# Cross-attention, self-attention and top-2 experts on one core: four banks for the first keys, new queue orders, and a last stage with two DMA queues and eight gathering buffers

### What does this kernel compute?

```python
x = x + xattn(layernorm(x), ctx, Wq, Wk, Wv, Wo, bo)          # 16 heads of 64, keys and values from ctx
h0 = layernorm(x)
h  = h0 + attention(layernorm(h0, ln1), wq, wk, wv, wo, bo)   # causal, 16 heads of 8
f  = layernorm(h, ln2)
scores = f @ gate_w                                           # 8 experts
topk_scores, topk_idx = top_k(scores, 2); probs = softmax(topk_scores)
out_e = (silu(f @ w1[e]) * (f @ w2[e])) @ w3[e]               # hidden 256
out = x + (h + sum over the two experts of probs * out_e)
```

### Which lines change?

The first four key blocks go to four PSUM banks (ga, px, ob, wo) in place of one, so keys 1 to 3 no longer wait for the block before them to be split. The split of the value weights and the small table ecap move out of the setup, to slots -4 and -1 and slot 4; so does GpSimd's clearing of k_diag, to slot 0. VectorE's copy of the routing base moves to the front of a slot; TensorE's small products in the lent bank (misc, in the bank of the scores) move ahead of the transposes of self-attention; GpSimd's norms of layer 1 move behind the normalising of the probabilities, in two slots. In the last stage ScalarE, and no longer SyncE, reads the expert's number and issues the load of the weights; gathers have eight buffers in place of two, go two per slot once self-attention is over, and have two slots until they are added and two more until the store; and in slots 151 to 157, ahead of the last phase, one tile goes into a slot in place of two (three slots more in all before the last tile).

```diff
...
 RING = 8
+EG_RING = 8
 EO_RING = 4
...
                 continue
-            if len(up_slot) < tile0[p] + tiles_of[p]:
+            waiting = B_END < first_free < UNITS * (NG - 1) + FIRST_TILE_LAST
+            if not waiting and len(up_slot) < tile0[p] + tiles_of[p]:
                 up_slot.append(first_free)
...
         done_at = max(done_at, up_slot[tile0[p] + tiles_of[p] - 1] + 3)
+        turn_no = 0
         for g in gs:
...
                 gather_slot[NB * g + b] = done_at
-                done_at += 1
-    LAST = max(gather_slot.values()) + 3
+                turn_no += 1
+                done_at += 1 if done_at <= B_END or turn_no % 2 == 0 else 0
+    gather_order = sorted(gather_slot.items(), key=lambda item: item[1])
+    LAST = max(gather_slot.values()) + 5

...
         mt_hi = sb("mt_hi", [DE, HEADS, P], F32R)
+        mt_hi0 = nc.sbuf_base - 8 * 1024
         mt_lo = sb("mt_lo", [DE, HEADS, P], F32R)
...
         eo = sb("eo", [P, 2, P])
-        eg = sb("eg", [P, 2, 2, P])

...
         late_wst = [at(f"late_wst{i}", [P, RING // 2, 3, HID], F32, o + 2 * 1024) for i, o in enumerate((g_hi0, g_lo0))]
+        eg = at("eg", [P, EG_RING, 2, P], F32, mt_hi0)
         late_eo = at("late_eo", [P, EO_RING, P], F32, hat_hi0)
...
             return eo_stored[tile_phase[i]][j % 4], 16 * (j // 4 + 1)
+
+        def key_bank(j):
+            return (ga, px, ob, pwo)[j] if j < 4 else ga

...
         R3 = 12
-        gathered, comb0_done, comb_done = [sem(f"gathered{i}") for i in range(2)], sem("comb0_done"), sem("comb_done")
+        gathered, comb0_done, comb_done = [sem(f"gathered{i}") for i in range(EG_RING)], sem("comb0_done"), sem("comb_done")

...
                             sp.wait_ge(scattered[m], 64 * n)
-                e = sp.value_load(tl[0:1, 0, i:i + 1], min_val=0, max_val=EXPERTS - 1)
                 n = sp.value_load(tl[0:1, 1, i:i + 1], min_val=0, max_val=blocks_of[tile_phase[i]] - 1)
...
                 sp.dma_start(rows_of(i), srt[p][bass.ds(n, 1)].rearrange("n p d -> p (n d)")).then_inc(landed(i, "rows")[0], 16)
+                if in_tail[i]:
+                    return
+                e = sp.value_load(tl[0:1, 0, i:i + 1], min_val=0, max_val=EXPERTS - 1)
                 if prior >= 0:
...
             def store_out(s):
-                for n, t in gather_slot.items():
-                    if t + 2 == s:
-                        sp.wait_ge(comb_done, sum(u <= t for u in gather_slot.values()))
+                for k, (n, t) in enumerate(gather_order):
+                    if t + 4 == s:
+                        sp.wait_ge(comb_done, k + 1)
                         sp.dma_start(out_v[n // NB][:, n % NB, :], acc[:, n, :]).then_inc(out_stored, 16)
...
                     pe.wait_ge(wkt_done, 2)
-                else:
-                    pe.wait_ge(gl_done, j)
-                split3(ga[:], mt_hi[:, j % HEADS, :], mt_lo[:, j % HEADS, :], ctx_hi[:, g % 2, :],
+                elif j >= 4:
+                    pe.wait_ge(gl_done, j if j > 4 else 1)
+                split3(key_bank(j)[:], mt_hi[:, j % HEADS, :], mt_lo[:, j % HEADS, :], ctx_hi[:, g % 2, :],
                        ctx_lo[:, g % 2, :]).then_inc(ga_done, 1)
...
                 output_a(s - 2)
+                misc(s)
                 transposes_b(s - 1 - OFF_B, s)
...
                     down(i)
-                misc(s)
                 for i in early_in(up_slot, s):
...
                                    ACT.Copy).then_inc(wqt_done, 1)
-                act.wait_ge(wv_landed, 16)
-                act.activation(wv_hi[:], wv_in[:], ACT.Copy).then_inc(wvh_done, 1)
                 for i in range(4):
...

+            def split_wv():
+                act.wait_ge(wv_landed, 16)
+                act.activation(wv_hi[:], wv_in[:], ACT.Copy).then_inc(wvh_done, 1)
+
             def split_qk():
...
                 act.activation(th[:, i % 2, :], up_bank(i)[:, 0:2 * P], ACT.Tanh, scale=0.5).then_inc(th_done, 1)
+
+            def late_weights(i):
+                p = tile_phase[i]
+                if i == T0:
+                    act.wait_ge(sa_done, NU)
+                if i == tile0[p] or i == T0:
+                    act.wait_ge(list_step, R3 * (p + 1))
+                e = act.value_load(tl[0:1, 0, i:i + 1], min_val=0, max_val=EXPERTS - 1)
+                if i - RING >= T0:
+                    act.wait_ge(dn_done, i - RING + 1)
+                act.dma_start(wst_of(i).rearrange("p m h -> p (m h)"),
+                              w_moe[bass.ds(e, 1)].rearrange("e p h -> p (e h)")).then_inc(landed(i, "weights")[0], 16)

...
                 act.wait_ge(ga_done, j + 1)
-                act.activation(g_hi[:, j // Q4 % 2, j % Q4, :], ga[:], ACT.Copy).then_inc(gh_done, 1)
+                act.activation(g_hi[:, j // Q4 % 2, j % Q4, :], key_bank(j)[:], ACT.Copy).then_inc(gh_done, 1)

...
                 top_two(s)
+                for i in tiles_in(load_slot, s):
+                    if in_tail[i]:
+                        late_weights(i)
+                if s == -4:
+                    split_wv()
                 if s == 4:
...
                                              op0=ALU.mult, op1=ALU.subtract).then_inc(mtl_done, 1)
+
+            def split_wv():
                 dve.wait_ge(wvh_done, 1)
                 dve.tensor_tensor(wv_lo[:], wv_in[:], f32(wv_hi[:]), ALU.subtract).then_inc(wvl_done, 1)
+
+            def table_rows():
                 dve.wait_ge(tables, 1)
...
                 dve.wait_ge(gh_done, j + 1)
-                dve.tensor_tensor(g_lo[:, j // Q4 % 2, j % Q4, :], ga[:], f32(g_hi[:, j // Q4 % 2, j % Q4, :]),
+                dve.tensor_tensor(g_lo[:, j // Q4 % 2, j % Q4, :], key_bank(j)[:], f32(g_hi[:, j // Q4 % 2, j % Q4, :]),
                                   ALU.subtract).then_inc(gl_done, 1)
...
             def combine(s):
-                for k, (n, t) in enumerate(sorted(gather_slot.items(), key=lambda item: item[1])):
-                    if t + 1 != s:
+                for k, (n, t) in enumerate(gather_order):
+                    if t + 2 != s:
                         continue
-                    dve.wait_ge(gathered[k % 2], 32 * (k // 2 + 1))
+                    dve.wait_ge(gathered[k % EG_RING], 32 * (k // EG_RING + 1))
                     dve.wait_ge(acc_done, n + 1)
-                    dve.scalar_tensor_tensor(out=acc[:, n, :], in0=eg[:, k % 2, 0, :], scalar=pp[:, 0, n:n + 1],
+                    dve.scalar_tensor_tensor(out=acc[:, n, :], in0=eg[:, k % EG_RING, 0, :], scalar=pp[:, 0, n:n + 1],
                                              in1=acc[:, n, :], op0=ALU.mult, op1=ALU.add).then_inc(comb0_done, 1)
                     dve.wait_ge(comb0_done, k + 1)
-                    dve.scalar_tensor_tensor(out=acc[:, n, :], in0=eg[:, k % 2, 1, :], scalar=pp[:, 1, n:n + 1],
+                    dve.scalar_tensor_tensor(out=acc[:, n, :], in0=eg[:, k % EG_RING, 1, :], scalar=pp[:, 1, n:n + 1],
                                              in1=acc[:, n, :], op0=ALU.mult, op1=ALU.add).then_inc(comb_done, 1)
...
             for s in range(FIRST, LAST + 1):
+                place_base(s)
                 max_a(s)
...
                 extra(s - 1)
-                place_base(s)
                 index_f32(s, False)
...
                 list_row(s - 3, False)
+                misc_first(s)
                 pt_copy_b(s - 1 - OFF_B)
-                misc_first(s)
                 output_add(s - 2)
...
                 combine(s)
+                if s == -1:
+                    split_wv()
                 if s == 4:
                     split_qk()
+                    table_rows()

...
                 for n, r in enumerate(LN1):
-                    if (g := at_slot(s, r + 1)) is None:
+                    if (g := at_slot(s, r + 2)) is None:
                         continue
...
             def gather(s):
-                for k, (n, t) in enumerate(sorted(gather_slot.items(), key=lambda item: item[1])):
+                for k, (n, t) in enumerate(gather_order):
                     if t != s:
...
                     p = phase_of[n // NB]
+                    if k == 0:
+                        pool.wait_ge(ga_done, NU)
                     for i in range(tile0[p] + tiles_of[p] - 4, tile0[p] + tiles_of[p]):
                         pool.wait_ge(*stored(i))
-                    if k >= 2:
-                        pool.wait_ge(comb_done, k - 1)
+                    if k >= EG_RING:
+                        pool.wait_ge(comb_done, k - EG_RING + 1)
                     for i in range(2):
-                        pool.indirect_dma_start(eg[:, k % 2, i, :], None, srt_rows[p],
-                                                bass.IndirectOffsetOnAxis(idx[:, i, n:n + 1], 0)).then_inc(gathered[k % 2], 16)
+                        pool.indirect_dma_start(eg[:, k % EG_RING, i, :], None, srt_rows[p],
+                                                bass.IndirectOffsetOnAxis(idx[:, i, n:n + 1], 0)).then_inc(
```

(9 more changed lines are left out.)

### What did one profiled run look like?

How to read it: one execution, slowest core, us unless ns; L and a number is a source line. 1 busy time by engine, 2 the same in 40 slices (tenths; PEclk the granted TensorE clock), 3 DMA queues, 4 the chain that set the end, 5 groups by cost and what they waited for, 6 DMA issues and landing times.

```text
span 1035.2 us, 22741 instructions
## 1 busy us (share of the span) xinstructions
PE 851.4 (82%) x6596; PEld 680.3 (66%) x6596; DVE 704.7 (68%) x2028; ACT 617.1 (60%) x2722; POOL 603.5 (58%) x666
## 2 busy tenths in 40 slices
PE   4898898899889979979997999899978677766640
PEld 3677776677667767757775787778757566665540
DVE  4566577777677767767777888687777476766442
ACT  3676677777677767767775777677645344422210
POOL 2257367766857685777667666766384232645345
PEclk8899899999899989999998999899999899988985
DMA  9990300220031013002201241133144555777752
GB/s 290 288 256 1 112 22 9 65 73 17 12 96 49 14 37 92 22 19 63 67 24 47 87 128 53 52 95 114 49 122 150 173 166 166 205 212 203 209 165 61
DMA packets 125641, 105.77 MB, mean 102 GB/s; under 512 B 14736, under 2 KB 112272, under 8 KB 125520
## 3 DMA queue, kind: packets, MB, share of 16 engines
q1 hardware_dynamic: 121424, 95.92, 31.6%
q0 software_dynamic: 4096, 8.40, 2.7%
HBM read 61.68 MB, written 42.60 MB: 101 GB/s over the span
## 4 chain that ended last, share of the span: by engine, by line
PE 44%; DVE 13%; POOL 12%; issue 11%; SPq 8%; ACT 8%; DMA 4%; POOLq 0%; DVEq 0%
PE ps_tt L623 4%; PE ps_tt L596 4%; PE ps_sa L520 4%; PE ps_wo L636 3%; ACT p_a L905 3%; ACT p_b L916 3%; PE ps_sa L522 3%; PE ps_sa L521 3%; PE ps_ob L662 2%; DMA late_rows<-srt 2%; PE ps_oa L649 2%; PE ps_ga L520 2%; POOL srt L1602 2%; DVE pt_b L1063 2%; DVE nmax_a L1039 2%
## 5 line engine op out<-in xcount | busy, mean ns | idle before, releaser
L1526 POOL TENSOR_TENSOR p_a<-p_a,rden_a 128x512 f32<-128x512 f32 x128 | 133.3, 1041 | 214.4 <-DVE rden_a L1069 214.2
L916 ACT ACTIVATE p_b<-ps_sb,nmax_b 128x128 f32<-128x128 f32 x512 | 183.2, 391 | 26.5 <-DVE nmax_b L1046 26.5
L1533 POOL TENSOR_TENSOR p_b<-p_b,rden_b 128x512 f32<-128x512 f32 x128 | 133.3, 1042 | 100.0 <-DVE rden_b L1075 99.7
L905 ACT ACTIVATE p_a<-ps_sa,nmax_a 128x128 f32<-128x128 f32 x512 | 180.7, 370 | 3.4 <-DVE nmax_a L1039 2.9
L895 ACT ACTIVATE v_a<-ps_oa 128x256 f32<-128x256 f32 x128 | 49.2, 385 | 149.3 <-PE ps_oa L522 148.2
L916 ACT ACTIVATION_READ_ACCUMULATOR p_b<-ps_sb,nmax_b 128x1 f32 x512 | 118.4, 231 | 0.0
L1039 DVE TENSOR_REDUCE nmax_a<-ps_sa 128x4 f32<-128x512 f32 x128 | 87.8, 686 | 44.9 <-PE ps_sa L522 43.5
L1081 DVE TENSOR_TENSOR g_lo<-ps_ga,g_hi 128x512 fp32r<-128x512 f32 x128 | 88.1, 688 | 35.3 <-ACT g_hi L924 32.3
L1063 DVE COPY pt_b<-ps_tt 128x512 f32<-128x512 f32 x128 | 88.4, 691 | 28.5 <-PE ps_tt L623 26.4
L905 ACT ACTIVATION_READ_ACCUMULATOR p_a<-ps_sa,nmax_a 128x1 f32 x512 | 107.3, 210 | 0.0
L1055 DVE COPY pt_a<-ps_tt 128x512 f32<-128x512 f32 x128 | 87.8, 686 | 23.2 <-PE ps_tt L596 21.6
(11 more groups left out here) (209 smaller groups left out, 2209.0 us busy)
## 6 DMA issues: line engine op xcount, KB each, us to landing
late_wst<-in_w_moe SPq DMA_DIRECT2D x67, 384.0 KB, 3.5
srt<-zeros SPq DMA_DIRECT2D x16, 1024.0 KB, 9.3
kqs<-kq_hi SPq DMA_DIRECT2D x32, 256.0 KB, 2.4
wst<-in_w_moe SPq DMA_DIRECT2D x18, 384.0 KB, 3.2
q_stk<-kqs SPq DMA_DIRECT2D x64, 96.0 KB
k_diag<-kqs SPq DMA_DIRECT2D x128, 48.0 KB
late_rows<-srt SPq DMA_DIRECT2D x67, 64.0 KB, 2.4
srt<-late_eo SPq DMA_DIRECT2D x67, 64.0 KB, 2.8
```

The source lines that it names most:

```text
L905: a = act.activation(p_a[:, u % 2, h, :], sa[:, tok(h)], ACT.Exp, bias=nmax_a[:, u % 2, h:h + 1], accum_out=den_a[:, u % 2, h:h + 1])
L916: a = act.activation(p_b[:, w % 2, h, :], psb[:, tok(h)], ACT.Exp, bias=nmax_b[:, w % 2, h:h + 1], accum_out=den_b[:, w % 2, h:h + 1])
L1526: pool.tensor_tensor(p_a[:, u % 2], p_a[:, u % 2], rden_a[:, u % 2, :].unsqueeze(2).to_broadcast([P, Q4, P]), ALU.mult).then_inc(pna_done, 1)
L1533: pool.tensor_tensor(p_b[:, w % 2], p_b[:, w % 2], rden_b[:, w % 2, :].unsqueeze(2).to_broadcast([P, Q4, P]), ALU.mult).then_inc(pnb_done, 1)
```

### What were the times without the change?

| what | before |
|---|---|
| median of three runs | 1035.74 us (1034.3 to 1036.74) |
| profiled execution | time 1037.0 us, span 1035.2 us |
| busy: TensorE, VectorE, ScalarE, GpSimd | 851.4, 704.7, 617.1, 603.5 us |
| 0 to 25 us: TensorE busy, granted clock, DMA share | 11.40 us, 0.83, 1.02 |
| 100 to 800 us: TensorE busy, granted clock, DMA share | 627.36 us, 0.97, 0.21 |
| 900 to 950 us: TensorE busy, GB/s, DMA share | 34.08 us, 212, 0.75 |
| 1000 to 1035 us: TensorE busy, GpSimd busy | 1.37 us, 19.88 us |
| one indirect gather on GpSimd (64 in all) | 955 ns |

### Did it help?

Run time went down by 4.4%.

| | before | changed |
|---|---|---|
| median | 1036.24 us | 990.76 us (987.25 to 993.01, 4 runs) |
| ratio | | 0.956, 95% interval 0.9526 to 0.9593 |
| profiled span, mean granted clock | 1035.2 us, 0.937 | 988.1 us, 0.966 |
| busy: TensorE, VectorE, ScalarE, GpSimd | 851.4, 704.7, 617.1, 603.5 us | 846.6, 708.2, 612.4, 602.8 us |

The account below looks back on a forecast made before the run. Limits were the key chain at the start, TensorE's 90% busy time in the steady stretch and SyncE's issue in the last stage. Gains of 7, 6, 12 and 17 us, less 2, gave 996 us (978 to 1015, 8 in 10).

Parts of the forecast that it names:

- collisions: Whole kernel: new collisions caused by the change, 2 us set against the 42 us off.
- start: Before the first scores: four of the key blocks' handovers lose waits of 1.3 to 1.4 us; 7 us off.
- steady stretch: Middle of the kernel: the routing base's 8.0 us of waits mostly go, other orders move small waits; 6 us off.
- last stage: Last stage: two loads per slot move from SyncE to ScalarE, 6.07 us slots become about 4.8; 12 us off.
- end: Behind the last tanh: of 36 us only eight gathers, their landing and the stores remain, about 19 us; 17 us off.
- new orders can give little: Steady stretch: TensorE is busy 90% of the time, so reordering gains little; 6 us off taken.
- a possible loss: Start: some of the 7 us may be lost if the second group's x comes late behind the zero fills.
- the forecast's way to slower: Last stage: ScalarE waits for weight buffers, stretching each of 38 slots by 1.5 us; 1045 us; slower given 0.04.

### Why the sum held and its terms did not

The forecast was 996 us, 42 us off less 2 us for collisions; measured were 990.8 us, 45.5 us off. The total fell within the range, but its four terms (start, steady stretch, last stage, end) were 7, 6, 12 and 17 us, and the traces give 0.6, 17.1, 20.4 and 9.0 us. The errors cancelled, and that was luck. Below, unit n stands for the start of VectorE's maxima of cross-attention unit n, and slot 149 for those of the last self-attention unit.

**Main cause.** The largest part of the gain is GpSimd's new order. In every slot 16k from slot 32 on, the norms of the next group's layer 1 stood in GpSimd's queue ahead of this group's layer 2 norms, for which TensorE's gate transposes wait. The kernel before, GpSimd and then TensorE:

```profile
268.06 1.06 POOL L1541 TENSOR_TENSOR rs<-ve,half 128x4 f32<-128x4 f32 x1
269.23 1.59 POOL L1546 TENSOR_SCALAR nrm<-x_res,mv,rs 128x128 f32<-128x128 f32 x2
270.80 0.71 POOL L1580 TENSOR_TENSOR rs<-ve,half 128x2 f32<-128x2 f32 x1
271.61 1.58 POOL L1587 TENSOR_SCALAR nrm<-y,mv,rs 128x128 f32<-128x128 f32 x2
```

```profile
269.57 0.42 PE L662 MATMUL ps_ob<-pt_b,v_b 128*32 128x128 f32 x8 [0.20 <-DVE pt_b L1063]
273.33 0.66 PE L723 MATMUL ps_tt<-ident,nrm 128*128 128x128 f32 x2 [3.33 <-POOL nrm L1587]
273.64 0.78 PE L520 MATMUL ps_sa<-g_hi,hat_hi 128*128 128x512 f32 x1
```

The first two lines of GpSimd, 2.7 us, are what the urgent ones queued behind; TensorE idled for 3.33 us; and the same kind of matmul that takes 0.48 to 0.50 us elsewhere then took 0.78. Two stretches of that trace (us; busy us of TensorE, weight load, VectorE, ScalarE, GpSimd; then the granted clock, DMA share, GB/s):

```profile
269.00:276.00 7.00, 3.47 (x24) 2.19 (x21) 2.54 (x7) 2.09 (x8) 6.78 (x10) 0.76 0.00 0
272.60:279.40 6.80, 6.07 (x21) 5.01 (x22) 2.25 (x4) 3.14 (x15) 5.07 (x7) 0.50 0.00 0
```

With GpSimd's order alone in the old kernel the time fell from 1036.3 to 1008.0 us, with 31.7 us off units 16 to 127; with that order alone taken out of the changed kernel it rose to 1022.2 us. The same 4,778 matmuls between units 16 and 127, first in the kernel before, then with GpSimd's new order alone, then in the changed kernel, then in the changed kernel with the lent bank's order put back (columns as above):

```profile
90.80:753.90 663.10, 600.08 (x4778) 470.35 (x4776) 487.56 (x1394) 477.83 (x2178) 439.60 (x480) 0.97 0.18 56
```

```profile
92.90:724.30 631.40, 584.23 (x4778) 458.01 (x4776) 486.10 (x1394) 475.65 (x2178) 438.57 (x480) 1.00 0.19 58
```

```profile
90.20:736.20 646.00, 593.51 (x4778) 458.47 (x4776) 490.20 (x1395) 474.96 (x2178) 438.92 (x480) 1.00 0.18 57
```

```profile
90.00:712.80 622.80, 582.72 (x4778) 458.43 (x4777) 487.78 (x1396) 474.00 (x2178) 438.60 (x480) 1.00 0.20 59
```

From the first to the second line TensorE's idle time falls by 15.8 us (63.0 to 47.2) and its busy time by 15.9 us (600.1 to 584.2) as the clock goes from 0.97 to 1.00: half of the gain is the wait itself, and the other half is work done at the full clock (six stretches of 6.8 us at half speed cost at most 20.4 us).

**The step that failed most: "new orders can give little" (6 us).** It took a TensorE busy for 90% of the time as a ceiling. But an engine at half clock counts as busy, and the 3% of clock missing in that stretch, which the forecast's table showed, were half of the gain. It also priced the two orders as small gains of one sign. The routing base copied earlier did give 7.3 us, close to its listed 8.0 us of waits (units 16 to 127 took 630.1 us with it and the lent bank's order both put back, and 622.8 us with the lent bank's alone). The lent bank's products ahead of the self-attention transposes, together with VectorE's reading of them ahead of its copy of those transposes, cost 23.2 us: with this order put back the kernel took 964.55 us in place of 990.76. The products wait for ScalarE's exponentials, which read the same bank, of the same slot; in the old order four transposes (about 0.5 us) ran during that wait, in the new one they come after it, and VectorE's copy of them then comes too late for the next product; which of the two engines' orders costs more was not run. The listed waits for the exponentials on the products' three lines are 13.2 us with the new order and 0.4 with the old, those for the copy 19.5 and 8.9 us, while three others (for pt_a, kq_lo and the gate's norms) are 12.8 us shorter with the new order. By the last two lines above, 12.4 us of the 23.2 are idle time of TensorE, and 10.8 us are busy time, for the same matmuls at the same clock; my reading, which no run tests, is that a matmul behind a wait no longer overlaps the one before it. So the stretch's 17.1 us are 31.7 off by GpSimd's order, some 7 off by the routing base and 23 on by the lent bank's order, with 1 to 2 us of cross effects.

**Start (7 us): right about the bank, wrong about what follows.** Unit 0 started 4.4 us earlier and unit 16 only 0.6 us. The key blocks followed each other at 1.45 us in place of 3.07, but the first two units then took 2.4 us more than before: their matmuls were at the lower clock, which lasted until 36.1 us (0.63 us each in place of 0.40), and TensorE waited 0.7 us for the value split in its new place. In the kernel with the lent bank's order and the routing base put back the clock was at full from 23.3 to 30.2 us, and the first unit took 3.9 us in place of the 4.7 here and the 3.6 before, which suggests that the clock is the larger part of that unit's loss and not all of it. Later VectorE waited 2.0 us for the second group's x, which the zero fills ahead of it in SyncE's queue held at the same time as before; that unit took 1.1 us more. The forecast had named this wait as a possible loss and left it out of the sum. With the start and the gathers put back together unit 0 came 5.9 us and unit 16 only 2.0 us later; over the profiled executions of eight kernels unit 16 started at 89.0 to 90.2 us with the new start and at 90.8 to 92.9 us with the old, so the change is worth 2 to 3 us there (0.6 us in the pair compared above).

**Last stage (12 us): mechanism right, size too small.** It said that SyncE's issue set a slot's 6.07 us and that the second queue would leave about 4.8. With the weight loads put back on SyncE alone the kernel took 1010.8 us, and the stretch from unit 127 to the last tanh went from 224.8 back to 248.3 us (245.2 before the change), with TensorE again waiting 40.9 us for rows. Slots of two tiles near the end came to 4.2 us, where like slots with the loads on SyncE took 5.7, and the stretch got 20.4 us shorter: the term was mis-sized by the pace of a slot and by how many slots SyncE bounded. ScalarE did not lengthen the slots, which was the forecast's way to slower, but its queue is now the chain there. (The forecast put that way at 1045 us; 38 slots at 1.5 us, 57 us, and no gain at the end, 17 us, on top of 996 us are 1070 us.) The Trainium skill ("DMA: Bandwidth & Descriptors", section "Rules for kernel authors") says that issuing from several engines adds no bandwidth and only saves issue time. The traces agree with the saving: TensorE's waits for rows are 6.3 us in place of the 40.9 with the loads on SyncE. From slot 149 to the last tanh the mean DMA share is 0.72 before and 0.71 after, on 98.7 and 92.8 us; the 16 engines were not full in either, so this does not test the bandwidth.

**End (17 us): half.** It counted only the last phase's eight gathers behind the last tile. In fact 16 were left at the last tanh, because the second phase's 24 gathers (groups 4 to 6) could begin only at 941.8 us, after GpSimd had waited 29.0 us for the last stores of that phase. From there 32 gathers ran back to back, 1.25 us each, to 981.6 us. Eight of them more than counted are 10 us, close to the 8 us that were missed. With two buffers, one sequence gathered per slot and the addition one slot later again, and the start put back, the stretch behind the last tanh was 37.0 us, so the buffers, pairs and slots of distance are together worth 9.9 us there.

### What carries over to other kernels?

In an in-order queue look for the slots in which two periodic tasks fall together, and put first the one that the busiest engine waits for; here a stall of 3 us on TensorE cost also the slower clock behind it. Do not move a step that waits for a fresh result ahead of one that could run during that wait, even if its own result comes sooner. Test every reordering of a bundle alone: this one was 26 us better without one of its parts.

### What did the runs show of the hardware that was not expected?

- TensorE's granted clock fell at single waits of 2.4 to 3.4 us in a stretch that was busy 90% of the time. With GpSimd's old order in the changed kernel it was at half for 3.4 us also at 179 us, around a wait of 1.54 us (178.6 us); in the kernel before, a wait of 1.55 us at the same place (179.1 us) went without a fall. In the kernel with the new order alone, waits of up to 1.2 us in units 16 to 127 were followed by none.
- An indirect gather held GpSimd for 0.94 us and the next one started 1.25 us after it, through all 32 in a row; landing took 2.4 to 4.8 us, and with eight buffers GpSimd waited only 0.3 us for a free one. With two buffers the pace was 1.36 us.
- Between 33 and 70 us most of the zero fills held SyncE's issue for 3.0 to 4.1 us each, so a load of 256 KB issued at 49.8 us could not leave earlier though its consumer was 2 us ahead.
